# Graph attention on one core: transposes ahead of the scores, and scores on two 64-row tiles

## The diff under test

On TensorE a unit now runs its transposes first, then the score of the unit five ahead, then the piece of attention or projection; before, the score came first. On VectorE the copy of the transposed block comes ahead of the mask step. A score is now four matmuls in place of two: rows 0 to 63 of the array have both parts of q and serve keys 0 to 511, rows 64 to 127 have the same queries again and serve keys 512 to 1023. Each makes a pass over the high part of the keys and one over the low part, added up in PSUM. The keys' tile is laid out for this; as many bytes are moved as before.

```diff
-        k4 = [sb(f"k4_{g}", [P, HG, N], F32R) for g in range(G)]
+        k4 = [sb(f"k4_{g}", [P, HG, 2, QH], F32R) for g in range(G)]
...
                     if what == "k":
-                        dst = k4[arg[0]][r * 2 * HD:(r + 1) * 2 * HD, j, arg[1] * QH:(arg[1] + 1) * QH]
+
+                        dst = k4[arg[0]][arg[1] * QP:(arg[1] + 1) * QP, j, r, :]
                         src = rows[:, r, :].unsqueeze(1).broadcast_to([HD, 2, QH])
...
                 wait_for(pe, masked_ready, U * b + u - 1)
-                for n in range(N // QH):
-                    mm = pe.matmul(scores[u % 2][:, n * QH:(n + 1) * QH], q4[half][:, j, qt * P:(qt + 1) * P],
-                                   k4[g][:, j, n * QH:(n + 1) * QH], start=True, stop=True)
+                for part in range(2):
+                    for r in range(2):
+                        rows = slice(r * QP, (r + 1) * QP)
+                        mm = pe.matmul(scores[u % 2][:, r * QH:(r + 1) * QH], q4[half][rows, j, qt * P:(qt + 1) * P],
+                                       k4[g][rows, j, part, :], start=(part == 0), stop=(part == 1))
                 mm.then_inc(scores_ready, 1)
...
                 for s in range(U):
+                    transposes(b, s)
                     if s + AHEAD < U:
                         score(b, s + AHEAD)
                     elif not last:
                         score(b + 1, s + AHEAD - U)
-                    transposes(b, s)
...
+                    take_block(b, s)
                     if s + AHEAD < U:
                         mask_and_min(b, s + AHEAD)
                     elif not last:
                         mask_and_min(b + 1, s + AHEAD - U)
-                    take_block(b, s)
```

## The computation

```python
h = relu(layernorm(x))                       # x: (8, 1024, 256)
q, k, v = (h @ W + b for W, b in ...)        # split into 8 heads of 32
scores = q @ k.T / sqrt(32) + (1 - adj) * -1e9
out = softmax(scores) @ v                    # per head
y = x + out @ Wo + bo
```

## The kernel as it stood

| What | us |
|---|---|
| median of 3 runs (lowest to highest) | 1294.19 (1292.21 to 1294.32) |
| the profiled execution's own time | 1290.98 |
| its span in the trace | 1289.2 |
| TensorE matmul busy | 1217.3 (94%) |
| TensorE weight load busy | 672.0 (52%) |
| VectorE busy | 1074.5 (83%) |
| ScalarE busy | 1035.8 (80%) |
| GpSimd busy | 713.8 (55%) |
| mean granted clock of TensorE | 0.988 |

### One profiled run, no edit

The page is one execution under the profiler, slowest core; times in us unless marked ns, Lnnn a source line. Parts: engine busy times, 40 slices in busy tenths (PEclk is TensorE's granted clock), DMA queues, the critical chain, the costliest instruction groups (busy, mean ns, idle before and its releaser), DMA issues.

```text
span 1289.2 us, 36935 instructions
## 1 busy us (share of the span) xinstructions
PE 1217.3 (94%) x12672; PEld 672.0 (52%) x12672; DVE 1074.5 (83%) x2346; ACT 1035.8 (80%) x1793; POOL 713.8 (55%) x651
## 2 busy tenths in 40 slices
PE   6799999999899998999989999899998999999987
PEld 4445555555455554555545555455554555555544
DVE  5798888988789887998879978799787997888885
ACT  3788788888788886888878888788887888887885
POOL 3667455664547644576455754557445674454543
PEclk9899999999999998999999999999999999999999
DMA  7441224313143131432315222243123322224101
GB/s 227 150 107 34 67 67 107 92 35 87 48 108 91 46 88 36 113 86 60 75 39 133 79 51 75 57 111 91 34 75 89 100 71 54 63 64 111 42 2 50
DMA packets 70338, 100.34 MB, mean 78 GB/s; under 512 B 10496, under 2 KB 36352, under 8 KB 70144
## 3 DMA queue, kind: packets, MB, share of 16 engines
q1 hardware_dynamic: 70144, 97.82, 29.0%
HBM read 22.28 MB, written 8.39 MB: 24 GB/s over the span
## 4 chain that ended last, share of the span: by engine, by line
PE 88%; DVE 6%; issue 4%; SPq 1%; DMA 1%; DVEq 0%; ACT 0%; ACTq 0%
PE block_t L397 24%; PE scores L385 21%; PE parts L413 20%; PE prep L337 10%; PE prep L344 5%; PE prep L361 5%; DVE ring L533 3%; PE prep L350 2%; DVE probs_t L547 2%; SPq L234 1%; PE prep L331 1%; DMA k<-ring 0%; PE block_t L361 0%; PE block_t L337 0%; DVE rowmin L533 0%
## 5 line engine op out<-in xcount | busy, mean ns | idle before, releaser
L690 POOL TENSOR_SCALAR ring<-ring,rowinv 128x1024 f32<-128x1024 f32 x512 | 574.6, 1124 | 541.0 <-DVE rowinv L539 528.5
L533 DVE CUSTOM_DVE_ANT_0 ring<-scores,mask 128x1024 f32<-128x1024 f32 x512 | 625.1, 1221 | 178.1 <-PE scores L385 168.3
L626 ACT ACTIVATE ring<-ring,rowmin 128x1024 f32<-128x1024 f32 x512 | 590.0, 1152 | 92.9 <-DVE rowmin L533 81.9
L385 PE MATMUL scores<-k,q 128*128 128x512 f32 x1024 | 417.4, 489 | 21.4 <-issue 18.0
L397 PEld LDWEIGHTS block_t<-ident,ring 64*128 64x128 f32 x8192 | 303.2, 140 | 232.2 <-issue 232.2
L635 ACT COPY probs_t<-block_t 128x512 f32<-128x512 f32 x512 | 300.0, 586 | 135.3 <-PE block_t L397 134.5
L397 PE MATMUL block_t<-ident,ring 64*128 64x64 f32 x8192 | 367.1, 229 | 36.0 <-DVE probs_t L547 29.3
L547 DVE COPY probs_t<-block_t 128x512 f32<-128x512 f32 x512 | 351.2, 686 | 3.9 <-PE block_t L397 3.8
L385 PEld LDWEIGHTS scores<-k,q 128*128 128x128 f32 x1024 | 169.4, 191 | 268.3 <-DVE rowmin L533 140.9
L413 PE MATMUL parts<-probs_t,v 128*32 128x512 f32 x2048 | 276.5, 613 | 0.8 <-DVE probs_t L547 0.8
L626 ACT ACTIVATION_READ_ACCUMULATOR ring<-ring,rowmin 128x1 f32 x512 | 96.2, 188 | 0.0
(11 more groups left out here) (55 smaller groups left out, 426.8 us busy)
## 6 DMA issues: line engine op xcount, KB each, us to landing
q<-split SPq DMA_DIRECT2D x248, 128.0 KB, 2.7
k<-split SPq DMA_DIRECT2D x240, 128.0 KB, 2.7
xh<-in_x_dram SPq DMA_DIRECT2D x32, 256.0 KB, 4.1
res<-in_x_dram SPq DMA_DIRECT2D x32, 256.0 KB, 3.0
out_dram<-res SPq DMA_DIRECT2D x32, 256.0 KB, 2.1
mask<-in_adj_dram SPq DMA_DIRECT2D x8, 512.0 KB, 6.8
k<-ring SPq DMA_DIRECT2D x16, 128.0 KB, 2.8
q<-ring SPq DMA_DIRECT2D x8, 128.0 KB, 2.8
```

The source lines that it names most:

```text
L385: mm = pe.matmul(scores[u % 2][:, n * QH:(n + 1) * QH], q4[half][:, j, qt * P:(qt + 1) * P], k4[g][:, j, n * QH:(n + 1) * QH], start=True, ...
L533: dve.tensor_tensor_reduce(ring[:, slot, :], scores[u % 2][:, :], mask[:, half * QT + qt, :], 1.0, 3.4e38, ALU.add, ALU.min, rowmin[:, slo ...
L626: act.activation(ring[:, slot, :], ring[:, slot, :], ACT.Exp, bias=rowmin[:, slot:slot + 1], scale=-1.0, accum_out=rowsum[:, slot:slot + 1 ...
L690: pool.tensor_scalar(ring[:, slot, :], ring[:, slot, :], rowinv[:, slot:slot + 1], 1.0, ALU.mult, ALU.mult).then_inc(probs_ready, 1)
```

## A guess before measuring

The prediction took TensorE to bound the kernel and summed 1294 us, less 25 for its wait on VectorE's copy, less 10 for scores on two tiles, to 1259 us, with a range of 1205 to 1310.

## Timing with the edit

Run time went up by 6.4%.

The changed kernel takes 1375.42 us (median of 4 runs, 1373.67 to 1378.54) against 1293.6 us, a ratio of 1.0637 (95% interval 1.0614 to 1.0659): slower by 82 us. The granted clock is 0.989, as before.

What follows compares the result with a forecast made beforehand.

Steps and rivals of the forecast that it cites:

- with the copy first, it can run while TensorE does the score, so I take off 25: VectorE's block copy, put before the mask, runs during TensorE's score: 25 of the transposes' 29.3 us wait saved.
- The net at 0.02 us gained per unit: Scores on two 64-row tiles: hidden loads against four loads for two, net 0.02 us gained per unit, 10 us in 512.
- The rival named in the prediction, 1367 us: One of two additional score loads per unit uncovered at 191 ns: 98 us, less 25 saved; slower in general 0.27.
- that TensorE bounds the kernel before: In the kernel before, TensorE sets the time: busy 94% of the span, 88% of the chain that ended last.
- that the two tiles run together: Two 64-row score tiles on TensorE run at once, streaming as many columns as before; if not, worse than 1367 us.
- that the change could be worth something: The whole kernel gets faster, 1294 to 1259 us, with a chance of 0.64.
- 35 had been forecast: Whole change: 25 us from TensorE's wait for VectorE's copy and 10 us from scores on two tiles.

## Looking back

### Why the prediction was wrong

**The main cause of the slower kernel is a ring across three engines that the new orders close**: transposes, VectorE's copy, mask, exponential, ScalarE's copy, and the transposes two units later. In one stretch of the trace these steps took 5.14 us, 2.57 us a unit, where TensorE's steps in the kernel before took 2.39, waits included. In the order of before the same walk spans three units and is too short to bind (1.71 us a unit, an estimate); it is called open then, and closed at two. Three numbers show it. With ScalarE's exponential moved one unit back, and nothing changed in TensorE's program or in VectorE's order of copy and mask (its inverse of the sum moved along), the changed kernel took 1260.47 us in place of 1375.42, while the same move in the kernel before took 1290.72 us beside 1290.28, so it is worth nothing by itself. The new orders without the new scores took 1412.55 us. And a needless copy of 0.39 us per unit on ScalarE cost 66 us with the ring closed and 6 us with it open.

**The step that failed: "with the copy first, it can run while TensorE does the score, so I take off 25".** In place of 25 us gained, the two orders alone lost 120 us. The wait that the prediction looked at behaved as it said: TensorE stood 29.3 us for VectorE's copy before and 0.4 us after. But the prediction followed the change of VectorE's order only to TensorE. The mask, put behind the copy, now starts after the transposes; ScalarE needs the mask's row minimum for the exponential, and has its own half of the block to copy behind that. The wait came back, larger, at the engine whose program the change did not touch: TensorE's wait for ScalarE's copy went from nothing listed to 108.6 us, and ScalarE's wait for the row minimum from 81.9 to 318.7 us. The profile before gave a warning: in ScalarE's program the exponential stands between two copies of the block, and its wait for the row minimum was already in the list with 81.9 us in 278 places, more than the 29.3 us that the prediction looked at. In the trace of the changed kernel ScalarE keeps to this order even when the copy could go first:

```profile
35.16 1.11 PE L400 MATMUL block_t<-ident,ring 64*128 64x64 f32 x16 [1.92 <-ACT probs_t L638]
37.46 1.15 ACT L629 ACTIVATE ring<-ring,rowmin 128x1024 f32<-128x1024 f32 x1 [2.56 <-DVE rowmin L536]
38.61 0.56 ACT L638 COPY probs_t<-block_t 128x512 f32<-128x512 f32 x1
```

The transposes were through at 36.27 us, ScalarE stood idle until 37.46 us for the row minimum, and the copy of that block came behind the exponential, at 38.61 us. The Trainium skill (PSUM — Partial Sum Buffer, section Engine vs sequencer instructions) says that ScalarE's queue is strictly first in, first out; the trace agrees, with these 2.56 us.

**"The net at 0.02 us gained per unit" for the scores on two tiles was wrong in what it weighed.** The score's own loads cost nothing that shows: behind an attention piece the score took 0.664 us from start to start with the tiles alone and 0.701 before, so the four loads are hidden at least as well as the two were. What the prediction left out is the 128-row projection piece ahead of 64-row work. Before, the 128-row score behind it started while the piece was still in the pipeline, and both took 1.555 us; the 64-row score starts later, and both take 1.666. With the order of before and only the scores changed, the kernel was 23 us slower (1315.11 us), 0.044 us lost per unit. In the new orders the piece stands ahead of the transposes, 64-row work, with either kind of score, and its step is long in both (1.112 us with 128-row scores, 1.149 with 64-row ones, waits of the ring included). There the tiles only gain: the transposes pass into a score of the same tile shape after 0.509 us in place of 0.647, and VectorE's mask waits 3.6 us for scores in place of 53.0. On top of the new orders the tiles were worth 37 us (1412.55 to 1375.42 us); how the 37 us divide between these two was not measured.

**The rival named in the prediction, 1367 us, is close to the measured time by chance.** It had one of the two new loads uncovered in each unit, 98 us. No such load shows: in the changed kernel the score's loads have 4.0 us of idle time before them in the whole run, and transposes and score together take 1.196 us, against 1.297 in the same order with 128-row scores and 1.447 before.

**Right:** that TensorE bounds the kernel before (88% of the chain that ended last), that the two tiles run together (behind an attention piece the four 512-column matmuls of a score pass in 0.66 us where two took 0.70), and that the change could be worth something. With the ring opened by the later exponential, the new orders and the tiles together are worth 32 us (1260.47 us), where 35 had been forecast; but that is another kernel, and how the 32 us divide between orders and tiles was not measured.

**Open:** the new order of TensorE and that of VectorE were only tried together, so what each would do alone was not measured. By the program, VectorE's new order closes the ring by itself. TensorE's new order with VectorE's old one would tie the transposes to the score, the mask, VectorE's copy and the next transposes within one unit, about 0.65 (transposes) + 0.66 (score) + 1.22 (mask) + 0.69 (copy) = 3.2 us, an estimate from steps and lengths measured in these kernels. Nor is it settled why the ring binds only in part: a longer step on ScalarE cost 66 us where 100 would have been paid if it bound every unit. The 5.14 us hold 0.47 us of ScalarE's copy of a head's result, which only one unit in four has; without it the ring is 4.67 us for two units, beside 4.70 us of TensorE's steps with the ring open (2 x 2.350, the waits left there included), so that either can be the longer from unit to unit. That is worked out, not tried.

### What to carry to other kernels

When the order of one engine is changed, follow every buffer it fills to the next engine and look at what stands behind that step in the next engine's own order, until the walk comes back to where it began; add up the ring and divide by the units it spans. An operation for a unit far ahead, placed in front of one that is needed now, is harmless only as long as its input comes from a step that does not depend on the present unit. A shift of one unit in the order of the engine that the change left alone can open such a ring; here it took off 115 us, and in the kernel before, where the ring was open anyway, it changed nothing (1290.72 us beside 1290.28).

### What the runs showed of the hardware

A change between 128-row and 64-row tiles on TensorE has a price that depends on what stands ahead of it. A projection piece recorded as two 128x512 matmuls, followed by a 128-row score, passed on to it after a median of 0.56 us; followed by 64-row scores or transposes, after 1.06 us. First the kernel before, then the one with the tiles alone:

```profile
707.71 1.13 PE L337 MATMUL prep<-h_t,wq_sb 128*128 128x512 f32 x2
708.27 1.02 PE L385 MATMUL scores<-k,q 128*128 128x512 f32 x2
709.27 0.71 PE L397 MATMUL block_t<-ident,ring 64*128 64x64 f32 x16
```

```profile
710.25 1.13 PE L338 MATMUL prep<-h_t,wk_sb 128*128 128x512 f32 x2
711.31 0.73 PE L388 MATMUL scores<-k,q 64*128 64x512 f32 x4
711.90 0.31 PE L400 MATMUL block_t<-ident,ring 64*128 64x64 f32 x3
```

The 0.5 us between the two starts is not the price, since the score that starts early also takes longer, 1.00 us in place of 0.59 here. Over all projection pieces, piece and score together went from a mean of 1.555 to 1.666 us, so the price is about 0.11 us a pair. Attention pieces show none of it: a median of 1.00 us ahead of either score. Their own tile, 128x32, is another than the next step's in both cases. And 64-row transposes followed by a 64-row score pass on after 0.51 us, where 0.64 us went by ahead of anything with 128 rows.

Loads overlap running matmuls in both cases: the 16 loads of the transposes, on alternating halves of the rows, follow one another every 36 ns, and in the kernel before the load of the 128-row score at 708.25 us came while the piece of 707.71 us, on the same rows and 1.13 us long, still ran. The Trainium skill (TensorE: Matmul & The Clock Gate, section The mechanism) says in its list that a weight load overlaps running matmuls only where it goes to another group of rows, and above the list that a background weight buffer lets it overlap too. The trace agrees with the list for the 64-row steps, but not for that load at 708.25 us.
